# Moving layer norm and table rows into the edge loops of a four-layer graph network

## The diff under test

Call the layers 0 to 3 as the code does ("layers one and three" are 0 and 2). With `EARLY` = 20, the first 20 blocks are normalised and published inside the loops of layers 0 and 2, three to five blocks behind the edges; the last `U` = 5 blocks are left for the old code after the loop, with one round of `publish`. The boundary between layers 1 and 2 keeps its five rounds. In layer 2 the gates of the first 20 blocks also move into the loop. In layer 3, 22 blocks are normalised in the loop, and each block has its own store. The loops' first `U` + 1 and last three blocks are unrolled. Semaphores of the setup are merged into one pair.

```diff
+EARLY = NB - U
+        row_next = aggT[:, :, :].rearrange("p k c -> p (k c)")[:, 5 * P:5 * P + KW * D]
-        def blocks(eng, peel, body):
-            for b in range(peel):
-                body(b, b)
-            with eng.Fori(peel, NB) as b:
-                body(b, peel)
+        def blocks(eng, body):
+            for b in range(U + 1):
+                body(b)
+            with eng.Fori(U + 1, NB - 3) as b:
+                body(b)
+            for b in range(NB - 3, NB):
+                body(b)
+        def early(b, lag):
+            return not isinstance(b, int) or 0 <= b - lag < EARLY
+        def bodies(l):     # rounds of publish, and where its semaphores stand
+            return (NB // U if l in (0, 2) else 1), (0, NB, NB + U, 2 * NB + U)[l], (0, U, U + 1, 2 * U + 1)[l]
 # SP, at the end of a block (lag 5 in layer 0, 6 in layer 2)
+                        if l == 3:
+                            if since(b, 4):
+                                store(b - 4)
+                        elif early(b, lag):
+                            store(b - lag)
 # ACT, at the start of a block; root is Sqrt, sine is Sin
+                        if l == 0 and early(b, 5):
+                            own(b - 5, early(b, 4))
+                        if l != 3 and early(b, 4 if l == 0 else 5):
+                            turned(b - (4 if l == 0 else 5))
                             transposed(b - 1)
+                        if l == 2 and early(b, 3):
+                            sine(b - 3)
+                        if since(b, 3) if l == 3 else early(b, 3 if l == 0 else 4):
+                            root(b - (4 if l == 2 else 3))
+                        if since(b, 3):
+                            nc.scalar.activation(small[:, 15, 4:5], blk_id[:, 0:1], FC[l]["act"])
 # PE, at the start and at the end of a block (lag 4 in layer 0, 5 in layer 2)
+                        if l == 0 and early(b, 5):
+                            own(b - 5)
+                        if l != 3 and early(b, lag):
+                            turned(b - lag)
                         ...
                         mm(ps_node[:, 0:wagg], zeros_bf[:, 0:P], zeros_bf[:, 0:wagg], start=False, stop=True)\
                             .then_inc(asem["agg_closed"], 1)
+                        if l != 3 and early(b, lag):
+                            rows(b - lag)
 # DVE, at the end of a block
-                        if l != 2 and first == 2:
-                            update(b - 2)
+                        if l != 3 and early(b, 4 if l == 0 else 5):
+                            published(b - (4 if l == 0 else 5))
+                        if since(b, 3) if l == 3 else early(b, 3 if l == 0 else 4):
+                            normalised(b - (4 if l == 2 else 3))
+                        if l == 2:
+                            if early(b, 3):
+                                gated(b - 3)
+                                variance(b - 3)
+                            if early(b, 2):
+                                angle(b - 2)
+                        elif since(b, 2):
+                            update(b - 2, l == 3 or early(b, 2))
                         if l == 0:
                             ranked(b)
+                    def variance(c):
+                        ...
+                        v.tensor_scalar(col(14), me, mo, 0.5, ALU.add, ALU.mult)
+                        v.tensor_scalar(col(11), qe, qo, 1 / D, ALU.add, ALU.mult)
+                        v.tensor_tensor(col(10), me, mo, ALU.subtract).then_inc(ln_own, 1)
+                        ...
+                    def normalised(c):
+                        ...
+                        v.reciprocal(rstd, small[:, 12, ds(c, 1)]).then_inc(ln_own, 1)
+                        ...
+                            v.tensor_scalar(xs[:, 0:1, :], x, small[:, 14, ds(c, 1)], rstd, ALU.subtract, ALU.mult)\
+                                .then_inc(lsem["xs"], 1)
+                            dve.wait_ge(lsem["xs"], c + (lb + 1))
+                            v.tensor_scalar(x, xs[:, 0:1, :], 1.0, None, ALU.mult).then_inc(ln_own, 1)
+                    def published(c):
+                        dve.wait_ge(lsem["out_ps"], c + (lb + 1))
+                        ...
 # after the loop, for the columns and blocks that are left
-                sm = lambda c: small[:, c, :]
+                lo = (EARLY, 0, EARLY, NB - 3)[l]
+                sm = lambda c: small[:, c, lo:NB]
-            sp.dma_start(out.rearrange("(b p) d -> p b d", p=P), x_all[:, :, :]).then_inc(out_done, 16)
+            for c in range(NB - 4, NB):
+                store(c)
```

More of the change, by code:

```diff
@@ L347, in rounds @@
             body(0, True)
-            with eng.Fori(1, n) as u:
-                body(u, False)
+            if not isinstance(n, int) or n > 1:
+                with eng.Fori(1, n) as u:
+                    body(u, False)
         credits = []
@@ L411, in publish, with body @@
             def publish(l):
-                with sp.Fori(0, NB // U) as u:
+                n, pb, sb_ = bodies(l)
+                def body(u, first):
                     for k in range(U):
-                        sp.wait_ge(psem["row"], NB * l + u * U + k + 1 + U)
+                        g = u * U + k + (0 if n > 1 else EARLY)
+                        sp.wait_ge(psem["row"], pb + u * U + k + 1 + U)
                         sp.sem_inc(go, 1)
@@ L467, in _, with store, block_edges @@
                     np_ = passes(sp)
-                    with sp.Fori(0, NB) as b:
+                    lag = 5 if l == 0 else 6
+                    def store(c):
+                        if l == 3:
+                            sp.wait_ge(final, c + 1)
+                            sp.sem_inc(go, 1)
+                            sp.dma_start(out[ds(c * P, P), :],
+                                         x_all[:, ds(c, 1), :].rearrange("p o d -> p (o d)")).then_inc(out_done, 16)
+                            return
+                        sp.wait_ge(lsem["row"], c + (EARLY * (l // 2) + 1))
+                        sp.sem_inc(go, 1)
+                        if l == 0:
+                            sp.wait_ge(lsem["row2"], c + 1)
+                            sp.sem_inc(go, 1)
+                        sp.dma_start(table[l + 1][ds(c * P, P), :], row_next if l == 0 else row_out[:, 0, :])\
+                            .then_inc(lsem["stored"], 16)
+                    def block_edges(b):
                         n = table_reg(sp, 0, b, MAXB)
@@ L484, in _ @@
                     sp.sem_inc(go, 1)
+                    if l == 2:
+                        store(EARLY - 1)
                 if l == 1:
@@ L683, in body @@
                         if l in (1, 2):
-                            nc.scalar.activation(x_all[:, ds(u * U + k, 1), :], xs[:, k:k + 1, :], ACT.Copy)\
+                            nc.scalar.activation(x_all[:, ds(g, 1), :], xs[:, k:k + 1, :], ACT.Copy)\
                                 .then_inc(q["back"], 1)
-                rounds(act, NB // U, body)
+                rounds(act, n, body)
             publish(0)
@@ L753, in convolved, with own, turned @@
                             .then_inc(nsem["conv"], 1)
-                    def block_edges(b, first):
+                    def own(c, turned):
+                        act.wait_ge(lsem["own_ps"], c + 1)
+                        if turned:
+                            act.wait_ge(lsem["xT_ps"], c + 2)
+                        nc.scalar.activation(self_all[:, ds(c, 1), :], ps_win[:, 0:D].unsqueeze(1), ACT.Copy)\
+                            .then_inc(lsem["own"], 1)
+                    def turned(c):
+                        act.wait_ge(lsem["xT_ps"], c + (EARLY * (l // 2) + 1))
+                        nc.scalar.activation(xsT[:, 0, 0:P], ps_win[:, D:D + P], ACT.Copy)
+                        nc.scalar.activation(xsT[0:V, 0, P:2 * P], ps_win[0:V, D + P:D + 2 * P], ACT.Copy)\
+                            .then_inc(lsem["xT"], 1)
@@ new lines, in root, with sine @@
+                    def root(c):
+                        act.wait_ge(lsem["var_in"], c + (vb + 1))
+                        nc.scalar.activation(small[:, 12, ds(c, 1)], small[:, 11, ds(c, 1)], ACT.Sqrt)\
+                            .then_inc(lsem["var_out"], 1)
+                    def sine(c):
+                        act.wait_ge(lsem["ang_in"], c + 1)
+                        nc.scalar.activation(small[:, 8:10, ds(c, 1)], small[:, 6:8, ds(c, 1)], ACT.Sin)\
+                            .then_inc(lsem["ang_out"], 1)
@@ L783, in block_edges @@
                             .then_inc(asem["agg_out"], 1)
-                        if first > 0:
+                        if since(b, 1):
                             convolved(b - 1)
-                    blocks(act, 1, block_edges)
+                        if l == 0 and early(b, 4):
+                            act.wait_ge(lsem["out_ps"], b - 4 + 1)
+                            if since(b, 5):
```

(83 more changed lines are left out.)

213 lines of the change are left out of this document (146 added, 67 removed).

## What the kernel has to compute

```python
# x (3125, 160): 64 scalars and 32 vectors of 3 per node; 103125 edges sorted by dst
x = layernorm(x + L0(x, node_vec1, edge_attr_16, edge_attr_4, src, dst))   # mean over edges, gate alpha
x = layernorm(x + L1(x, edge_index, edge_attr_4))                          # sum over edges, bilinear update
x = layernorm(x + L2(x, node_vec1, edge_attr_4, edge_attr_8, src, dst))    # sum over edges, cos / sin of an angle
x = layernorm(x + L3(x, node_vec1, src, dst, edge_attr_4, edge_attr_10))   # sum over edges
# one of L0, L2, L3:
f = linear(x) * a;  sc = self(x) * a                  # per node: table row and own term
w = act(edge_scalars @ W1) @ W2                       # per edge, 192 wide
msg = products of w, f[src] and the 4 edge attributes # per edge
conv = linear(segment_sum(msg, dst)) * a              # per node
# L2: angle = 0.1 * linear(segment_sum) * a;  cos(angle) * sc + sin(angle) * conv
```

## Baseline

| quantity | before |
|---|---|
| median of 3 runs | 5555.88 us (5555.42 to 5566.71) |
| profiled execution: time, span | 5550.31 us, 5548.6 us |
| mean granted TensorE clock | 0.874 of full speed |
| PE busy | 4315.9 us (78%) |
| DVE busy | 2945.6 us (53%) |
| ACT busy | 1854.5 us (33%) |
| POOL busy | 3417.3 us (62%) |
| POOL in 4600 to 5000 us (layer 3) | 321 instructions, 302.50 of 400 us busy |

### One profiled run, no edit

The page is one execution under the profiler, slowest core; times in us unless marked ns, Lnnn a source line. Parts: engine busy times, 40 slices in busy tenths (PEclk is TensorE's granted clock), DMA queues, the critical chain, the costliest instruction groups (busy, mean ns, idle before and its releaser), DMA issues.

```text
span 5548.6 us, 112409 instructions
## 1 busy us (share of the span) xinstructions
PE 4315.9 (78%) x22963; PEld 2606.3 (47%) x22964; DVE 2945.6 (53%) x7492; ACT 1854.5 (33%) x6067; POOL 3417.3 (62%) x3399
## 2 busy tenths in 40 slices
PE   3888888877666666588888887878787688888887
PEld 2444444444545544456666653333333344444454
DVE  5566666653434333277777774444444544444444
ACT  1333333332222222133333442333333223344343
POOL 0777777735777777532323234777777547777776
PEclk8888988888787787788888887898989879999999
DMA  2222222222222222233223212222222222222222
GB/s 73 72 70 71 72 71 71 72 79 86 79 80 79 80 79 80 83 91 86 82 85 86 81 51 54 69 69 69 69 69 69 52 53 70 70 70 70 70 70 73
DMA packets 317015, 405.67 MB, mean 73 GB/s; under 512 B 124600, under 2 KB 227752, under 8 KB 316856
## 3 DMA queue, kind: packets, MB, share of 16 engines
q0 software_dynamic: 156288, 267.35, 18.3%
q1 hardware_dynamic: 155158, 135.00, 9.2%
q10 hardware_dynamic: 5538, 3.00, 0.3%
HBM read 319.26 MB, written 85.77 MB: 73 GB/s over the span
## 4 chain that ended last, share of the span: by engine, by line
POOL 17%; issue 16%; PE 14%; DMA 6%; DVE 3%; ACT 1%; SPq 1%; POOLq 1%; DVEq 0%; ACTq 0%
POOL gathered L582 16%; PE ps L1098 3%; PE ps L1080 3%; DMA idx_slot<-in_src_t 3%; DMA gathered<-msgs 3%; PE ps L1113 2%; PE ps L1068 2%; DVE attr L1343 1%; PE ps L908 1%; ACT ebuf L831 1%; PE ps L909 0%; PE ps L962 0%; SPq L435 0%; PE ps L930 0%; PE ps L889 0%
## 5 line engine op out<-in xcount | busy, mean ns | idle before, releaser
L582 POOL DMA_INDIRECT gathered<-table,idx_slot x2448 | 2334.5, 954 | 1055.9 <-issue 1042.8
L771 ACT ACTIVATE ebuf<-ps,mask_k 128x96 f32<-128x96 f32 (+1 forms) x3030 | 750.4, 339 | 1059.8 <-PE ps L955 1043.9
L564 POOL DMA_INDIRECT msgs<-gathered,idx_slot x808 | 787.7, 975 | 363.4 <-issue 176.6
L962 PE MATMUL ps<-ebuf 128*128 128x448 f32 (+1 forms) x1512 | 806.7, 618 | 198.2 <-DVE ebuf L1495 85.8
L1519 DVE TENSOR_TENSOR ebuf<-ps,gathered 128x256 f32<-128x256 f32 x606 | 257.3, 425 | 1148.1 <-POOLq L580 1050.8
L944 PE MATMUL ps<-w,hidT 64*128 64x192 f32 (+1 forms) x4872 | 727.9, 363 | 4.4 <-ACT hidT L697 4.4
L944 PEld LDWEIGHTS ps<-w,hidT 64*128 64x128 f32 (+1 forms) x4872 | 541.6, 198 | 346.6 <-issue 275.1
L955 PE MATMUL ps<-ebuf 128*32 128x320 f32 x4848 | 463.2, 455 | 266.1 <-DVE ebuf L1529 266.1
L1524 DVE TENSOR_TENSOR ebuf<-ps,gathered 128x384 f32<-128x384 f32 x1212 | 613.7, 548 | 0.0
L613 POOL TENSOR_TENSOR aggT<-x_all,conv_all 128x1024 f32 x75 | 162.7, 2194 | 677.4 <-DVE ebuf L1354 677.4
L936 PE MATMUL ps<-attr,w 128*128 128x256 f32 (+1 forms) x1224 | 526.1, 514 | 40.5 <-DMA attr<-in_a8T 17.2
(11 more groups left out here) (304 smaller groups left out, 5206.6 us busy)
## 6 DMA issues: line engine op xcount, KB each, us to landing
gathered<-msgs SPq DMA_DIRECT2D x244, 322.0 KB, 3.0
gathered<-table,idx_slot POOLq DMA_INDIRECT x2448
ebuf<-table SPq DMA_DIRECT2D x202, 75.0 KB, 2.0
msgs<-gathered,idx_slot POOLq DMA_INDIRECT x808, 2.4
table<-ebuf SPq DMA_DIRECT2D x25, 400.0 KB, 2.3
attr<-in_a16T SPq DMA_DIRECT2D x408, 16.0 KB
attr<-in_a8T SPq DMA_DIRECT2D x408, 8.0 KB
table<-row_out SPq DMA_DIRECT2D x75, 80.0 KB, 1.6
```

The source lines that it names most:

```text
L564: pool.indirect_dma_start(msgs[:, :], bass.IndirectOffsetOnAxis(ap=idx_slot[:, s0:s0 + 1], axis=0), gathered[:, h, j, :], None).then_inc(q ...
L582: pool.indirect_dma_start(gathered[:, h, j, 0:D], None, table[l][:, :], bass.IndirectOffsetOnAxis(ap=idx_slot[:, h * BT + j:h * BT + j + 1 ...
L771: last = nc.scalar.activation(stage[:, a, c1:c1 + V * m].rearrange("p (m c) -> p m c", c=V), win_chunks[:, c0:c0 + step * (m - 1) + 1:step ...
L962: mm(ps_node[:, 0:wagg], s2[:, a, :], stage[:, a, 0:wagg], start=False, stop=False)\
```

## Forecast, written ahead of the run

It took POOL's issue of gathers to bound the edge loops, with boundary work on the path. Gains of 66, 62 and 12 us, together 140, against a leak of 10 us gave 5426 us, range 5400 to 5490.

## Measured

Slower: a run takes 1.6% more time than it did.

The kernel after took 5649.36 us (median of 4 runs, 5649.08 to 5653.5), the one before 5556.35 us on the same chip: a ratio of 1.0162 with a 95% interval of 1.015 to 1.0174, slower by 93 us. The forecast was 5426 us.

What follows compares the result with a forecast made beforehand.

Steps and rivals of the forecast that it cites:

- The gains: At two layer boundaries and the kernel's end: work moved out of them lies on the path, 140 us won together.
- the boundary from layer 0 to 1: Between these layers POOL stands still; four of five rounds of 16.5 us go, 66 us won.
- the boundary from layer 2 to 3: Four of five rounds go, 43 us; smaller gate operations about 14 us, statistics about 5: 62 us won.
- the end: Normalising and store after the last layer: 16.8 us should shrink to about 5 us, 12 us less.
- the sign of the forecast: Whole kernel: chance 0.90 faster by over 0.2%, 0.03 within 0.2%, 0.07 slower.
- the leak of the loops: In the edge loops: 10 us lost in all, for blocks where POOL runs out of slots.
- 3 to 8 us of added work on DVE: In the loops: estimated extra DVE time per block from the work moved there.
- the wait for PE's rows: At a block's end DVE waits for PE's new rows, delaying the next block's masks and stalling PE; no size given.
- DVE's waits show room to catch up in most of them: In a block's eight halves of about 5 us, DVE's waits for landings were taken as room to catch up.
- The strongest way to the other side: Layers 0 and 2: DVE's chain outlasts the slots in all 20 blocks by 4 us or more, 160 us lost; slower: 0.07.

## Looking back

### Why the prediction was wrong

The main cause of the slowdown is the place of one eviction in DVE's program order. At each block's end DVE waits for table rows that PE makes only after closing the block, and everything else that DVE has to do there, with the next block's masks and products last, comes after that wait. Meanwhile POOL, which sets the pace with its gathers, uses up its four slots and stands still. In the profile of after DVE waits 142.8 us there over 20 blocks of layer 0 and 97.3 us over 20 of layer 2, POOL stands idle 158.3 and 76.0 us beyond its usual gaps (before: none), and the two edge loops grew by 170.4 and 79.2 us. With the eviction put at the end of the block's work on DVE, and nothing else changed, the loops came back to 1068.3 and 1029.5 us (1207.3 and 1098.7 with the change, 1036.9 and 1019.5 before it), and the kernel took 5446.7 us against 5547.2 us of the kernel before on the same chip, a ratio of 0.9809 (0.9793 to 0.9826).

- The gains were sized well. The forecast gave 66, 62 and 12 us for the boundary from layer 0 to 1, the boundary from layer 2 to 3 and the end; they measured 72.2, 67.3 and 13.4. So the sign of the forecast hung on what the loops lose; with the eviction last, the 5446.7 us, on another chip, lie in its range of 5400 to 5490 us.
- The term that failed is the leak of the loops, what blocks lose in which POOL runs out of slots: "I charge a leak of 10 us in all". It measured 249.6 us in layers 0 and 2, on average 8.5 and 4.0 us for each of 20 blocks. Two steps led to it.
- The first: the delay per block was thought to be 3 to 8 us of added work on DVE, an estimate that names no rows, with the wait for PE's rows named and not priced. Call the time from DVE's last product of a block to the next block's masks the pause. In a block of layer 0 it grew from 10.8 to 19.8 us: 6.0 us of the growth is the wait, and the added work is the other 3. In a block of layer 2 it grew from 2.1 to 16.8 us: 5.7 us is the wait, and the added work is the other 9.
- The second: "DVE's waits show room to catch up in most of them". That DVE waits for landings shows that it can make up for a delay by the block's end; it doesn't show that POOL is spared meanwhile. POOL sets the pace and had no idle time in the loops of before but the 0.30 us between issues, so a microsecond in which it finds no slot is never won back. What counts is how long a pause the slots bridge, and that can be read from pauses and stalls in three places. In layer 0 a pause of 19.8 us stalled POOL by 6.7 us beyond the usual 0.30, and with the eviction last a pause of 13.1 us did by 0.8; in layer 2 a pause of 16.8 us stalled it by 4.8. The differences are 13.1, 12.3 and 12.0 us: the four slots bridge about 12 to 13 us. With the eviction last, 15 pauses of about 10.9 us in layer 2 stalled POOL only once, by 0.3 us. So the 10.8 us of layer 0 before lay just below what the slots bridge, and the 2.1 us of layer 2 far below it.
- Beyond that length all is paid one for one. With PE's rows made later in layer 2 alone DVE waited 36.5 us more and the loop grew by 29.6; with nine small gate operations left out there, and the wait left in, it shrank by 41.7 and the pause by 2.3 us a block. So DVE's own work is part of the price too. The wait is called the main cause because it is what the order alone adds: with it gone and all the work left in, 208 of the 249.6 us came back.
- The strongest way to the other side was named rightly, DVE's chain outlasting the slots in every one of 20 blocks of both layers, but from 4 us a block and with a chance of 0.07; at that price it gave 5576 us. The trace of before had the numbers for more: the pause of 10.8 us at the end of a block in layer 0, and the 4.2 us from DVE's last masks to PE's close of the block, after which the rows are made.
- That the table loads of ACT would matter wasn't forecast, and they don't: without all 80 of them the loop of layer 2 took the same 1098.7 us.
- With the eviction last, the loops are still 31.4 and 10.0 us over those of before, where 10 us in all had been charged. The trace of that run tells where: POOL stands idle 26.7 and 7.3 us beyond its usual gaps. One stop ahead of each loop's last block makes 11.0 and 7.0 us of it; there POOL waits for indices whose load stands, in SP's program order, behind the store of the evicted rows. Most of the other 15.7 us in layer 0 are pauses of 13 us or a little more that stall POOL by some 0.8 us a block. What stays open is what either would be worth alone: no run moved that store, and none took the added work out of layer 0.

On queues: the Trainium skill says on the page "PSUM — Partial Sum Buffer", section "Engine vs sequencer instructions", that the queues of ScalarE, VectorE and GpSimdE are strict FIFO. The traces agree: in the kernel after nothing on DVE passes the eviction that waits for 6.04 us, though the operation behind it, in the run with the eviction put last, started without a wait, 0.2 us after the block's last masks had started.

### What to carry to other kernels

An engine that runs others' work in order pays for a wait with all that stands behind it: put an operation that needs a late product of another engine at the end of the stretch, behind what is ready. The same holds for a queue of transfers, where a load that others wait for can stand behind a store that has to wait. Work is free beside a saturated engine only as long as the longest pause stays within what the buffers bridge, so measure that pause (here from DVE's last product of a block to the next block's masks, 10.8 us before and 19.8 after in layer 0) and what the buffers bridge in us (here 12 to 13), and not the mean idle share. When work is moved out of a serial stage, price the new pause per block and multiply by the blocks before counting the gain.

### What the runs showed of the hardware

- Each of the 80 table loads of ACT in the two loops took 1283 ns, and the activation behind it started at once: in the kernel after a load started at 767.04 us and the next activation at 768.33, and the second load of that block followed this activation at 768.55, 0.02 us after its end. The Trainium skill gives about 1283 ns for the load on the page "ScalarE: Activation LUTs", section "What ACT_TABLE_LOAD costs", and 1380 ns more for a drain; the load agrees, and no drain shows here between a load and the activation ahead of it or behind it.
- Ahead of a block's masks in layer 0 DVE had 3.24 us before the change and 3.13 us after it in which the profile shows no wait ("issue"), and 2.47 us with the eviction last. In the trace of after, register work on DVE's own queue fills that stretch: between 771.71 and 774.74 us there are three loads of a block's counters into registers, 0.30 to 0.32 us each, with register operations between them. No run left them out. They are a fifth to a quarter of what the slots bridge, by the figures above.
- Before the change POOL's issue of a gather took 954 ns on average. With the usual gap of 0.30 us that is 1.25 us, and 816 gathers a layer make about 1020 us: this is what the loops of layers 2 and 3 took (1019.5 and 1020.2 us).
